# A two-way state-space layer with a ternary projection: buffer addresses, x added by DMA, and GpSimd's order

### Which function is being tuned?

```python
B, L, H, P = 4, 2048, 512, 128
def _s5(x, ...):                                  # once forward, once on x reversed in time
    Bu = x.astype(complex64) @ B_bar.T            # H -> P complex states
    _, xs = associative_scan(_bin_op, (La, Bu), axis=1)   # s[t] = Lambda_bar * s[t-1] + Bu[t]
    ys = real(xs @ C_tilde.T) + D * x
    return gelu(ys, approximate=False)
x = layernorm(x + y_f + flip(y_b))                # eps = 1e-5, no gain, no bias
w_ternary = clip(round(w / scale), -1, 1)         # scale = mean |w|
x = layernorm(x + einsum('bsi,oi->bso', x, w_ternary * scale))
```

### Which lines change?

- All small tensors that have a place ahead of the large ones are declared first, so that the large buffers begin at multiples of 2 KB; r has two copies, and the buffer "copied" is gone (its values, which nobody reads, go to r).
- The first direction's result gets x by a DMA from DRAM that accumulates in SBUF, issued by GpSimd; GpSimd's own addition remains for the second direction.
- The variance is made one column at a time with two scalars in one instruction; the squared mean comes from ScalarE. Both squares of a pair now stand ahead of its two sums.
- The first loads of the input weights and of x come in halves, in turn; six warm-up products stand where 20 stood, and PSUM is primed by them.
- Products of one chunk go by halves: all products of the high part, then those of the low part.
- GpSimd and ScalarE do some parts in another order: the split of chunk 5 one step earlier, the low sum earlier at two steps, and the low states ahead of the norm factors at TAIL_AT.

```diff
         x_a = sb("x_a", [HB, T])
...
-        d_sb = sb("d_sb", [2, HB])
...
-        r = sb("r", [HB, W])
-        square, copied = sb("square", [2, H]), sb("copied", [2, H])
+        r = sb("r", [2, HB, W])
+        square = sb("square", [2, H])
...
-                return {2: 3, 6: 4, 8: 5}.get(q)
+                return {2: 3, 6: 4, 7: 5}.get(q)
...
                     sp.wait_ge(seeded, HB * (n - 1))
-                    if opens(SCANNED[n - 2]):
-                        sp.wait_ge(added, 2 * (n - 1))
...
-            sp.dma_start(bt_raw[:, :, 0:2, :], bt_d[:, :, 0:2, :]).then_inc(bt_loaded[F_], 16)
-            load_for_visit(0)
-            sp.dma_start(bt_raw[:, :, 2:4, :], bt_d[:, :, 2:4, :]).then_inc(bt_loaded[B_], 16)
+            for e in range(2):
+                h = slice(2 * e, 2 * e + 2)
+                sp.dma_start(bt_raw[:, h, 0:2, :], bt_d[:, h, 0:2, :]).then_inc(bt_loaded[e], 16)
+                sp.dma_start(x_raw(0)[:, h, :], x_d[ORDER[0], :, h, :]).then_inc(x_first[0][e], 16)
+            sp.dma_start(bt_raw[:, :, 2:4, :], bt_d[:, :, 2:4, :]).then_inc(bt_loaded[2], 16)
...
+                    for h in pair:
+                        for bt in (bt_hi, bt_lo):
+                            for c in range(2):
+                                nc.tensor.matmul(out[:, c, :], bt[:, h, 2 * d + c, :], hi[:, h, :],
+                                                 start=(h == 0 and bt is bt_hi), stop=False)
+                    if d == F_:
+                        pe.wait_ge(x_lo_ready, part(i, e))
+                    for h in pair:
                         for c in range(2):
+                            mm = nc.tensor.matmul(out[:, c, :], bt_hi[:, h, 2 * d + c, :], lo[:, h, :],
+                                                  start=False, stop=(h == HB - 1))
...
-                for _ in range(20):
+                for _ in range(6):
                     nc.tensor.matmul(pf[:, 1, 0:P], over_h[:, :], over_h[:, :], start=True, stop=True)
-
-            def prime():
...
+                for k in range(2):
+                    for j in range(TB):
+                        mm = nc.tensor.matmul(py[:, k, P * j:P * j + P], over_h[:, :], over_h[:, :],
+                                              start=(j == 0), stop=(j == TB - 1), skip_group_check=True)
+                    mm.then_inc(primed, 1)
...
-                else:
-                    act.wait_ge(t_done, 2 * pair)
-                nc.scalar.activation(r[:, :, :], summed(pair), ACT.Identity, scale=inv_scale[:, 0:1]).then_inc(r_ready, 1)
+                elif pair >= 2:
+                    act.wait_ge(t_done, 2 * pair - 2)
+                nc.scalar.activation(r[:, pair % 2, :, :], summed(pair), ACT.Identity, scale=inv_scale[:, 0:1]).then_inc(r_ready, 1)
...
-                    nc.scalar.activation(copied[:, k, :], feed_bank(pf, pu, pair, k), ACT.Copy,
+
+                for k in range(2):
+                    nc.scalar.activation(r[:, pair % 2, 2 * k:2 * k + 2, :].rearrange("p a w -> p (a w)"),
+                                         feed_bank(pf, pu, pair, k), ACT.Copy,
                                          accum_out=plain_sum[:, pair % 2, k:k + 1]).then_inc(summed_up, 1)
...
+                nc.scalar.activation(mean_term[:, pair % 2, :], plain_sum[:, pair % 2, :], ACT.Square,
+                                     scale=float(np.sqrt(EPS) / H)).then_inc(eps_ready, 1)
...
             for q in range(TAIL_AT + 1, ALONE):
                 n = Y_OF[q]
+                if q == ALONE - 1:
+                    high(PAIRS[ALONE])
...
                 if opens(s):
-                    other = xb_of(n)[:, h, :]
+
+                    nc.gpsimd.dma_start(total, x_d[NK * s[0] + s[1], :, h, :], accum_op=ALU.add)\
+                      .then_inc(x_added[G_SLOT[s[0:2]]][e], 16)
                 else:
...
-                nc.gpsimd.tensor_tensor(total, total, other, ALU.add).then_inc(added, 1)
+                    pool.wait_ge(x_added[G_SLOT[s[0:2]]][e], 16 * k)
+                    nc.gpsimd.tensor_tensor(total, total, g2[:, e, :, :], ALU.add).then_inc(added, 1)
...
+                if q == LEAD - 1:
+                    sum_low(PAIRS[LEAD])
...
-            sum_low(PAIRS[LEAD])
             for q in range(LEAD, ALONE):
                 n = Y_OF[q]
                 if splits(q):
                     x_low(splits(q), 0)
+                if q == ALONE - 1:
+                    sum_low(PAIRS[q + 1])
                 add(n, 0)
                 if splits(q):
                     x_low(splits(q), 1)
                 if q <= TAIL_AT:
                     sum_low(PAIRS[q + 1])
+                if q < TAIL_AT:
                     norm_factors(PAIRS[q])
                 if scan_of(q):
                     states_low(n + 1)
-                if q > TAIL_AT:
+                if TAIL_AT < q < ALONE - 1:
                     sum_low(PAIRS[q + 1])
+                if q >= TAIL_AT:
                     norm_factors(PAIRS[q])
                 add(n, 1)
...
-                V.scalar_tensor_tensor(out=mean_term[:, :], in0=mean, scalar=-EPS / H / H, in1=mean,
-                                       op0=ALU.mult, op1=ALU.mult)
-                V.tensor_tensor(var_e[:, :], mv[:, :, 1], eps_term[:, pair % 2, :], ALU.add).then_inc(var_parts, 1)
-                V.tensor_scalar(neg_mean[:, :], mv[:, :, 0], -1.0, None, ALU.mult)
-                dve.wait_ge(var_parts, pair + 1)
-                V.tensor_tensor(var[:, :], var_e[:, :], mean_term[:, :], ALU.add).then_inc(var_ready, 1)
+                for k in range(2):
+                    V.tensor_scalar(neg_mean[:, k:k + 1], mv[:, k, 0:1], -1.0, None, ALU.mult)
+                for k in range(2):
+                    op = V.tensor_scalar(var[:, k:k + 1], mv[:, k, 1:2], eps_term[:, pair % 2, k:k + 1],
+                                         mean_term[:, pair % 2, k:k + 1], ALU.add, ALU.subtract)
+                op.then_inc(var_ready, 1)
```

More of the change, by code:

```diff
@@ L172, in sem @@
             return ctx.enter_context(nc.semaphore(name))
+        d_sb = sb("d_sb", [2, HB])
+        carry = sb("carry", [2, 2, 2])
+        square_sum, plain_sum, eps_term = sb("square_sum", [2]), sb("plain_sum", [2, 2]), sb("eps_term", [2, 2])
+        stats = sb("stats", [2, 6])
+        mv = sb("mv", [2, 2])
+        mean_term = sb("mean_term", [2, 2])
+        neg_mean = sb("neg_mean", [2])
+        rstd = sb("rstd", [2])
+        shift = sb("shift", [2])
+        ident = sb("ident", [P])
+        over_h, over_h_r = sb("over_h", [P]), sb("over_h_r", [P], f32r)
         x_a = sb("x_a", [HB, T])
@@ L191, in build @@
         st_lo = sb("st_lo", [2, T], f32r)
-        carry = sb("carry", [2, 2, 2])
         g = sb("g", [NG, HB, T])
@@ L197, in build @@
         s_lo = sb("s_lo", [2, HB, W], f32r)
-        r = sb("r", [HB, W])
-        square, copied = sb("square", [2, H]), sb("copied", [2, H])
+        r = sb("r", [2, HB, W])
+        square = sb("square", [2, H])
         res = sb("res", [TB, H])
-        square_sum, plain_sum, eps_term = sb("square_sum", [2]), sb("plain_sum", [2, 2]), sb("eps_term", [2, 2])
-        stats = sb("stats", [2, 6])
-        mv = sb("mv", [2, 2])
         stats_r, mv_r, r_var = sb("stats_r", [2, 6]), sb("mv_r", [2, 2]), sb("r_var", [2, 2])
-        mean_term = sb("mean_term", [2])
-        var_e = sb("var_e", [2])
         var = sb("var", [2])
[L209 to L214, removed]
         magic = sb("magic", [2])
@@ L222, in build @@
         pf = ctx.enter_context(nc.psum_tensor("pf", [P, 2, T], f32))
-        bt_loaded = [sem(f"bt_loaded_{d}") for d in range(2)]
+        bt_loaded = [sem(f"bt_loaded_{k}") for k in ("f_0", "f_1", "b")]
         out_weights_loaded, wt_loaded, par_loaded = map(sem, ("out_weights_loaded", "wt_loaded", "par_loaded"))
@@ L241, in build @@
         x_first = [[sem(f"x_first_{i}_{e}") for e in range(2)] for i in range(2)]
+        x_added = [[sem(f"x_added_{k}_{e}") for e in range(2)] for k in range(NG)]
         xa_loaded, xb_loaded = ([sem(f"{n}_loaded_{k}") for k in range(2)] for n in ("xa", "xb"))
@@ L252, in build @@
         t_done, squared, summed_up, eps_ready = map(sem, ("t_done", "squared", "summed_up", "eps_ready"))
-        ff_done, w_stats, w_moments, var_parts, var_ready = map(sem, (
-            "ff_done", "w_stats", "w_moments", "var_parts", "var_ready"))
+        ff_done, w_stats, w_moments, var_ready = map(sem, ("ff_done", "w_stats", "w_moments", "var_ready"))
         rstd_ready, shift_ready = sem("rstd_ready"), sem("shift_ready")
@@ L351, in load_for_scan @@
                     sp.wait_ge(seeded, HB * (n - 3))
-                    sp.wait_ge(added, 2 * (n - 3))
                 elif n >= 2:
                     sp.wait_ge(seeded, HB * (n - 1))
-                    if opens(SCANNED[n - 2]):
-                        sp.wait_ge(added, 2 * (n - 1))
                 sp.dma_start(xb_of(n), x_d[NK * b + c]).then_inc(xb_loaded[n % 2], 16)
@@ L410, in u_products @@
```

(89 more changed lines are left out.)

### What does the profiler show before the change?

The page is one execution under the profiler, slowest core; times in us unless marked ns, Lnnn a source line. Parts: engine busy times, 40 slices in busy tenths (PEclk is TensorE's granted clock), DMA queues, the critical chain, the costliest instruction groups (busy, mean ns, idle before and its releaser), DMA issues.

```text
span 540.6 us, 7103 instructions
## 1 busy us (share of the span) xinstructions
PE 519.4 (96%) x2336; PEld 414.4 (77%) x2336; DVE 440.2 (81%) x679; ACT 402.2 (74%) x639; POOL 443.6 (82%) x265
## 2 busy tenths in 40 slices
PE   9999999979999999999999999999999999899995
PEld 7587777758878888778887888877887887677783
DVE  8999989984798867996878777998679688787584
ACT  3755485586878797778878788787877878788872
POOL 7999687997969797897878889697878966699973
PEclk9999999999999999999999999999999999999999
DMA  7422244343415344332533333253441225331233
GB/s 279 188 78 78 79 135 141 104 165 133 137 48 190 116 156 156 115 119 79 191 121 137 138 142 130 79 182 129 156 156 39 92 105 195 116 118 39 79 118 116
DMA packets 19812, 68.62 MB, mean 127 GB/s; under 512 B 2368, under 2 KB 3392, under 8 KB 15680
## 3 DMA queue, kind: packets, MB, share of 16 engines
q1 hardware_dynamic: 19776, 68.17, 35.3%
HBM read 51.39 MB, written 16.78 MB: 126 GB/s over the span
## 4 chain that ended last, share of the span: by engine, by line
PE 68%; DVE 12%; POOL 10%; ACT 5%; issue 4%; POOLq 0%; DVEq 0%; ACTq 0%
PE py L463 8%; PE py L455 8%; PE py L457 7%; PE pf L501 7%; PE pf L496 6%; PE pu L435 6%; PE pu L425 6%; PE pu L430 6%; PE pf L483 3%; PE pu L419 3%; POOL rstd L922 3%; POOL st_lo L915 2%; DVE pu L1110 2%; POOL s_lo L929 2%; PE pu L501 2%
## 5 line engine op out<-in xcount | busy, mean ns | idle before, releaser
L455 PE MATMUL py<-st_hi,ct_hi 128*128 128x512 f32 x256 | 103.9, 406 | 4.9 <-ACT py L665 4.5
L457 PE MATMUL py<-st_hi,ct_lo 128*128 128x512 f32 x256 | 101.1, 395 | 0.0
L942 POOL TENSOR_TENSOR g<-g 128x1024 f32<-128x1024 f32 x32 | 76.9, 2406 | 22.3 <-ACT g L690 22.2
L942 POOL TENSOR_TENSOR g<-g,x_b 128x1024 f32<-128x1024 f32 x32 | 78.5, 2454 | 14.2 <-ACT g L690 14.2
L915 POOL TENSOR_TENSOR st_lo<-st,st_hi 128x1024 fp32r<-128x1024 f32 x32 | 78.0, 2436 | 13.8 <-ACT st_hi L636 13.8
L690 ACT ACTIVATE g<-py 128x1024 f32<-128x1024 f32 x64 | 65.1, 1018 | 29.2 <-PE py L463 29.2
L929 POOL TENSOR_TENSOR s_lo<-g,s_hi 128x1024 fp32r<-128x1024 f32 x32 | 76.9, 2402 | 11.7 <-ACT s_hi L711 11.7
L665 ACT ACTIVATE py<-x_b,d_sb 128x512 f32<-128x512 f32 x124 | 80.8, 682 | 5.5
L1080 DVE TENSOR_TENSOR prod<-pu,tab 128x1024 f32<-128x1024 f32 x30 | 36.7, 1224 | 57.6 <-PE pu L435 56.6
L463 PE MATMUL py<-st_lo,ct_hi 128*128 128x512 f32 x256 | 70.1, 395 | 1.7 <-POOL st_lo L915 1.7
L636 ACT ACTIVATE st_hi<-st 128x1024 fp32r<-128x1024 f32 x32 | 33.9, 1059 | 46.2 <-PE py L463 46.2
(11 more groups left out here) (165 smaller groups left out, 1090.9 us busy)
## 6 DMA issues: line engine op xcount, KB each, us to landing
x_b<-x_dram SPq DMA_DIRECT2D x29, 1024.0 KB, 4.9
out_dram<-res SPq DMA_DIRECT2D x64, 256.0 KB, 2.0
x_a<-x_dram SPq DMA_DIRECT2D x28, 512.0 KB, 3.6
x_b<-x_dram SPq DMA_DIRECT2D x4, 512.0 KB, 8.3
g<-bt_dram SPq DMA_DIRECT2D x2, 512.0 KB, 5.8
g<-ct_dram SPq DMA_DIRECT2D x1, 1024.0 KB, 9.0
g<-wt_dram SPq DMA_DIRECT2D x1, 1024.0 KB, 12.1
x_a<-x_dram SPq DMA_DIRECT2D x1, 1024.0 KB, 6.9
```

Source lines behind the costliest of these rows:

```text
L455: nc.tensor.matmul(py[:, k, :], ct_hi[:, 2 * d + c, P * h:P * h + P], st_hi[:, c, :], start=False, stop=False, skip_group_check=True)
L457: nc.tensor.matmul(py[:, k, :], ct_lo[:, 2 * d + c, P * h:P * h + P], st_hi[:, c, :], start=False, stop=False, skip_group_check=True)
L942: nc.gpsimd.tensor_tensor(total, total, other, ALU.add).then_inc(added, 1)
```

### How long did it take before?

| what | value |
|---|---|
| median of 3 runs | 542.96 us (542.68 to 543.05) |
| profiled execution: its time, its span | 542.71 us, 540.6 us |
| TensorE busy | 519.4 us, 96% |
| VectorE busy | 440.2 us, 81% |
| ScalarE busy | 402.2 us, 74% |
| GpSimd busy | 443.6 us, 82% |
| share of the chain that ended last | TensorE 68%, VectorE 12%, GpSimd 10%, ScalarE 5%, issue 4% |
| granted clock | 0.998 |
| DMA share, hardware queue | 35.3% of 16 engines |

### What was expected?

The prediction took TensorE as the bound in the steady stage, with gains only outside it and from addresses: 543 - 4 - 3 - 1.5 - 0.5 = 534 us, range 528 to 540.5 us.

### Faster or slower?

The kernel now needs 1.4% less time.

The kernel went from 542.93 us (542.68 to 543.05) to 535.65 us (535.07 to 535.79): 7.3 us less, a ratio of 0.9864 with a 95% interval of 0.9847 to 0.9882. The profiled execution took 535.72 us with a span of 533.9 us, against 540.6 us before.

The account below looks back on a forecast made before the run.

Parts of the forecast that it names:

- TensorE bounds the steady stage: Steady stage: a 15.67 us step is matmuls alone, so taking half of GpSimd's additions (2.4 us each) gives nothing by itself.
- The buffers' new addresses give 0.5 us: Large buffers at new addresses: 0.5 us saved, as four output products take 0.93 us whatever their buffers are.
- 4 us ahead of the steady stage: Near 93.16 us: x additions go to DMA, sixth chunk's low half comes one step earlier; 4 us saved.
- 3 us behind the steady stage: After the steady stage: GpSimd makes the low state before waiting for the variance, without x's last addition ahead; 3 us saved.
- 1.5 us at the start: Before the first product at 8.00 us: loads in halves and priming moved ahead save about 1.5 us.
- The way to slower: Feed-forward products wait 0.3 us for ScalarE's squares in 22 steps: 6.6 us, 549.6 us without gains; slower had chance 0.08.

### Why the time came out as it did, and where the prediction's reasons failed

**The main cause.** The declarations were put in another order, and with that both operands of every product of 512 columns begin at the same place past a multiple of 512 bytes. Such a product then starts 227 ns after the one before it, where in the kernel before it was 234 ns for output products, whose operands stood 32 bytes apart, and 233 ns for feed-forward products, 64 bytes apart. With the new order of declarations alone the kernel before took 537.9 us in place of 542.7; with the old order put back the kernel after took 542.1 us in place of 535.7. So the addresses are worth 4.8 to 6.4 of the 7.3 us, and all other parts together 0.65 to 2.3 us. It is not the multiple of 2 KB that does it: with every large buffer 32 bytes past such a multiple the time was 535.8 us and the products ran at 227 ns. What in the hardware makes the distance count was not found out. The Trainium skill has, on the page "SBUF — State Buffer" under "Operand start alignment", only which start addresses are legal, and says that its runs timed nothing; the runs here put 6 to 7 ns per product on legal ones.

**The predicted 534 us was right in size and wrong in its reasons.** It added up four terms, and the one that it made least of carried the result. That the sum came within 2 us of the 535.65 us was luck: the term that was far too small made up for two that were too large.

- *TensorE bounds the steady stage, and fewer additions on GpSimd give nothing there.* Right in the main. With the 32 additions put back on GpSimd the stretch from pair 1 to pair 21 took 315.24 us in place of 314.56 us, and the whole 533.9 us, no more than with the DMA. Of the 20 steps in that stretch 13 were matmuls alone. In the other seven TensorE also waited for the normalisation of an earlier pair, in which GpSimd has a part, and the 0.7 us came from two of these (16.9 in place of 16.6 us each).
- *The buffers' new addresses give 0.5 us, since four products take 0.93 us whatever their buffers are.* This is the step that failed. The 0.93 us were those of output and feed-forward products, whose operands stood 32 and 64 bytes apart. The input products, in the same chain, took 0.45 us for two, and theirs stood at equal places. The chain of the kernel before has both:

```profile
431.08 0.45 PE pu L425 x2
...
436.11 0.93 PE pf L496 x4
```

  The 6 to 7 ns per product between them stood unexplained in the trace of before and were taken for a constant. Over 21 steps of 0.27 us that is 5.7 us of matmul time, and the term measured 4.8 to 6.4 us in all.
- *4 us ahead of the steady stage, because an addition and a low part on GpSimd ended a wait there.* Mis-sized, and in part misread: the addition at 93.16 us is that of the second direction's result, which the change does not take from GpSimd (the kernel after makes it at 92.67 us). From the first output products to the second pair's transposes it was 88.80 us before and 88.53 us with all but the addresses changed: 0.3 us. The low half of chunk 5 did come earlier (82.64 and 87.64 us in place of 95.58 and 102.09), but the loads became the wait: the one of x_b took 9.58 us on the chain, beside an accumulating DMA and two loads of x_a. With x added by GpSimd that stretch lasted 85.35 us; with the DMAs, and all buffers 32 bytes on, it lasted 86.90 us.
- *3 us behind the steady stage, because GpSimd makes a low state ahead of the norm factors.* The mechanism was there, and its size was not. In the kernel before, the low-state products of that step began 12.89 us after those of the step before, and in the kernel with the old addresses and all the rest of the change 11.56 us after: 1.3 us. But the norm factor came later by that order (the low state at 454.82 us, then the factor at 457.21 us in the kernel after), ScalarE's final scaling waited 1.83 us for it and held up the GELU behind it, so that the next step's output products came only 0.4 us earlier (12.61 in place of 12.97 us). The tail gained 1.1 us in that pair of traces, and the other 0.7 us show later: in the kernel before, the transposes waited for ScalarE to scale into the one copy of r, and with two copies the chain passes through VectorE's statistics there, which is shorter. The chain of the kernel before, and then that of the kernel after, at that place (start us, us, what):

```profile
504.96 0.89 PE pu L483 x8
...
505.87 1.16 ACT r L703
...
507.08 1.09 PE pu L483 x8
```

```profile
498.49 0.93 PE pf L487 x4
499.44 0.70 DVE stats L1172
...
500.85 0.62 DVE stats_r L1159
...
501.60 1.16 PE pu L482 x4
```

- *1.5 us at the start.* Nearly right: the first product began at 6.89 in place of 8.00 us, and the first output products 1.2 us earlier (0.7 to 1.2 us in the traces of the six kernels that have this start).
- *The way to slower, ScalarE's squares ahead of the sums.* It did not show: the waits list the feed-forward products for GpSimd and VectorE, under 1 us in all, and not for ScalarE. The output products did wait longer for ScalarE's seeds, 8.2 us in all where it was 4.5, all of the difference outside the steady stage.

**What was given back.** 20 steps of 0.27 us are 5.4 us, and the stretch from pair 1 to pair 21 got only 3.2 us shorter (317.78 to 314.56 us). In seven of the steps the transposes wait for banks that an earlier pair still holds, 3.0 us in all before and 4.9 us after. The last to end there is ScalarE's final scaling, but it has itself waited for VectorE's statistics and for GpSimd's norm factor, as in this chain of the kernel after:

```profile
156.25 1.62 POOL rstd L913
...
159.24 0.78 ACT res L724
...
160.15 1.06 PE pf L469 x8
```

That it is the faster products that lengthen these waits shows where the addresses alone were changed: the 13 other steps fell from 15.7 to 15.4 us, the seven kept their 16.0 to 16.8 us, and the waits came to 4.8 us. In those seven steps the normalisation is the bound, and matmul time taken away gives nothing.

**What stays open.** How much the accumulating DMAs cost. Without them the median was 1.7 us lower, and two things speak for a real cost: the loads that landed 3 us earlier, and a pair 1 that began 2.5 us earlier. Part of those 2.5 us is a slow clock, which after's profiled execution had and this one's did not; against the kernel with all buffers shifted by 32 bytes, which has the DMAs and kept its clock, pair 1 still began 1.5 us earlier (125.99 to 127.48 us). But that is one trace of each, and the intervals of the two ratios overlap (0.9847 to 0.9882 and 0.9826 to 0.9863).

### What carries over to other kernels?

Where a chain is matmuls end to end, compare the spacing of products of one shape across lines; a few ns between two lines are a cause to be looked for, not a constant, and here 6 ns over some 1,300 products were worth more than all other parts of the change. A small tensor declared between large ones shifts everything behind it, so put the small ones together and let both operands of a product start at the same place past a multiple of 512 bytes, at which the slices of these buffers begin; in this kernel, with fp32r products of 512 columns, that held at 0, 32 and 128 bytes past it alike. Before work is moved from an engine to the DMA, look at which loads share its stretch, and whether that engine ended any wait at all.

### What did the runs show of the hardware that was not expected?

The spacing of products depends on the distance between the start addresses of the moving and the stationary operand: 227 ns at none, 229 to 234 ns at 32, 64 and 128 bytes. At 64 bytes it also depended on which of the two lay higher: 229 to 231 ns with the moving operand higher, 233 ns with the stationary one. Other distances were not tried.

The spacing does not change at once. In the kernel before, the first five input products behind output products still started 229 to 235 ns apart, with operands at equal places, and only then 227 ns (medians over 19 steps); in the kernel after, the second to the sixth output product behind the transposes still started 227 to 232 ns apart (medians over 20 steps). And at the lower clock the distance made no difference: with the states and sums shifted, output products 32 bytes apart stood 427 ns from start to start in a stretch with a granted clock of 0.50, as those at equal places did in the kernel after.

TensorE's clock fell in some executions and not in others at the same place. After a gap of 2.43 us between starts near 110 us, six products in a row of the kernel after stood 427 ns apart, and the granted clock was 0.50 between 113 and 115 us, which is the lower level of 1.2 GHz; with all buffers shifted by 32 bytes the same gap of 2.43 us was followed by products at 226 to 236 ns and a granted clock of 1.00, and so was one of 2.68 us with x added by GpSimd. The six cost 6 x 0.2 = 1.2 us more, and with those on either side 1.6 us (from the start of the transposes to the first low-state product it was 6.67 us against 5.11 us with all buffers shifted), which is of the size of the spread between executions of one kernel. The Trainium skill, "TensorE: Matmul & The Clock Gate", Part 1, says that the clock is either full or half and nothing in between; the trace agrees, with a granted clock of 1.00 from 108 to 112 us and of 0.50 from 113 to 115 us.
